# Sorting 128 x 1568 edge keys in place of 128 x 2048, with each stage of exchanges over all columns, in a two-layer graph network

## What was changed

The keys fill 1568 columns (200,704 places for 200,000 edges). They are loaded so that 128 neighbours of the final order lie over the partitions of one column: exchanges within 128 neighbours are done "down" a turned layout of 13 x 128 = 1664 columns, the others "across" the 1568 columns of a straight layout, where a width that is no power of two leaves short rests and lone columns that are copied. There are again 171 stages, 105 down and 66 across, and 22 turns in four banks, the last bank short. Each stage runs over all columns at once and waits for the stage before; only the first and last stage next to a turn go bank by bank, and the sign changes are folded into the first stage after a turn. The sorted keys are then brought from the turned layout into rows by way of DRAM, and so are the indices and the counts on their way back. Beside the sort: 24 slabs of the scatter in `describe_edges` in place of 22; the encoder's layer norm with batch-norm statistics and ScalarE; and the end of `running_maximum` takes the runs that cross partitions into the node maxima by a product with a mask instead of a read and write in DRAM, splits the last slab in quarters, and holds what was `finish`.

```diff
-COLS = 2048
...
+COLS = 1568
+GROUPS = -(-COLS // P)
+WIDE = GROUPS * P
+TAIL_COLS = COLS - (GROUPS - 1) * P
...
-HOLDING = -(-EDGES // COLS)
...
-BLOCK_WORDS = BLOCKS + BLOCKS // 2
...
-SHARE = 22
+SHARE = 24
...
+            def down(bit, mirrored=False):
+                def stage(src, dst, lo, hi):
...
-                    a, b = slice(low * BANK, (low + 1) * BANK), slice(high * BANK, (high + 1) * BANK)
-                    done(v.tensor_tensor(dst[:, a], src[:, a], src[:, b][:, turn], ALU.min))
-                    done(v.tensor_tensor(dst[:, b][:, turn], src[:, a], src[:, b][:, turn], ALU.max))
+                    done(v.tensor_tensor(d[:, :, 0, :], s[:, :, 0, :], s[:, :, 1, turn], ALU.min))
+                    done(v.tensor_tensor(d[:, :, 1, turn], s[:, :, 0, :], s[:, :, 1, turn], ALU.max))
+                return stage
+            def across(bit):
+                def stage(src, dst, lo, hi):
+                    e = 1 << bit
+                    full = (hi - lo) // (2 * e) * 2 * e
+                    if full:
+                        s = src[:, lo:lo + full].rearrange("p (g t e) -> p g t e", t=2, e=e)
+                        d = dst[:, lo:lo + full].rearrange("p (g t e) -> p g t e", t=2, e=e)
+                        done(v.tensor_tensor(d[:, :, 0, :], s[:, :, 0, :], s[:, :, 1, :], ALU.min))
+                        done(v.tensor_tensor(d[:, :, 1, :], s[:, :, 0, :], s[:, :, 1, :], ALU.max))
+                    a, pairs = lo + full, max(hi - lo - full - e, 0)
+                    if pairs:
+                        x, y = slice(a, a + pairs), slice(a + e, a + e + pairs)
+                        done(v.tensor_tensor(dst[:, x], src[:, x], src[:, y], ALU.min))
+                        done(v.tensor_tensor(dst[:, y], src[:, x], src[:, y], ALU.max))
+                    lone = slice(a + pairs, min(a + e, hi))
+                    if lone.stop > lone.start:
+                        done(v.tensor_copy(dst[:, lone], src[:, lone]))
+                return stage
...
+            def signed_pair(ds, ss, negated):
+                for d, op in zip(ds, (ALU.min, ALU.max)):
+                    done(v.scalar_tensor_tensor(out=d, in0=ss[negated], scalar=-1.0, in1=ss[1 - negated], op0=ALU.mult, op1=op))
+            def signed_lone(dst, src, columns, bit):
+                factor = -1.0 if turns_over(bit, columns.start) == 0 else 1.0
+                done(v.tensor_scalar(dst[:, columns], src[:, columns], factor, None, ALU.mult))
+            def signed(bit):
+                def stage(src, dst, lo, hi):
+                    e = 1 << bit
+                    a = lo
+                    if lo % (4 * e) == 0 and hi - lo >= 4 * e:
+                        a = lo + (hi - lo) // (4 * e) * 4 * e
+                        s = src[:, lo:a].rearrange("p (g u t e) -> p g u t e", u=2, t=2, e=e)
+                        d = dst[:, lo:a].rearrange("p (g u t e) -> p g u t e", u=2, t=2, e=e)
+                        for u in range(2):
+                            signed_pair([d[:, :, u, t, :] for t in range(2)], [s[:, :, u, t, :] for t in range(2)],
+                                        turns_over(bit, lo + u * 2 * e))
+                    while a < hi:
+                        end = min(a + 2 * e, hi)
+                        pairs = max(end - a - e, 0)
+                        if pairs:
+                            at = [slice(a, a + pairs), slice(a + e, a + e + pairs)]
+                            signed_pair([dst[:, x] for x in at], [src[:, x] for x in at], turns_over(bit, a))
+                        if pairs < min(e, end - a):
+                            signed_lone(dst, src, slice(a + pairs, min(a + e, end)), bit)
+                        a = end
+                return stage
...
+            def over_top(src, dst, turn):
+                bit, e = COL_BITS - 1, 1 << (COL_BITS - 1)
+                pairs = COLS - e
+                whole = slice(0, BANK)
+                dve.wait_ge(turned_sbuf.sem, BANKS * turn + 2)
+                signed_lone(dst, src, slice(pairs, e), bit)
+                for at, bank in ((slice(0, BANK), 2), (slice(BANK, pairs), 3)):
+                    there = slice(at.start + e, at.stop + e)
+                    dve.wait_ge(turned_sbuf.sem, BANKS * turn + bank + 1)
+                    signed_pair([dst[:, at], dst[:, there]], [src[:, at], src[:, there]], turns_over(bit, 0))
                 ready[:] = [keys_step.value] * BANKS
...
+            def within(buffers, stages, width, turn=None, first_by_side=False):
+                for at, stage in enumerate(stages):
+                    src, dst = buffers[at % 2], buffers[(at + 1) % 2]
+                    first, last = at == 0 and turn is not None, at == len(stages) - 1
+                    if first and first_by_side:
+                        for lo, hi in ((0, 2 * BANK), (2 * BANK, width)):
+                            dve.wait_ge(turned_sbuf.sem, BANKS * turn + -(-hi // BANK))
+                            stage(src, dst, lo, hi)
+                        ready[:] = [keys_step.value] * BANKS
+                    elif first or last:
+                        if not first:
+                            dve.wait_ge(keys_step.sem, max(ready))
+                        for b in range(BANKS):
+                            if first:
+                                dve.wait_ge(turned_sbuf.sem, BANKS * turn + b + 1)
+                            stage(src, dst, b * BANK, min((b + 1) * BANK, width))
+                            ready[b] = keys_step.value
+                    else:
+                        dve.wait_ge(keys_step.sem, max(ready))
+                        stage(src, dst, 0, width)
+                        ready[:] = [keys_step.value] * BANKS
+            v.memset(raw[:, :, (GROUPS - 1) * P:], 0).then_inc(tail_set, 1)
             dve.wait_ge(iota_done, 1)
-            for b in range(PART_BITS):
...
-            done(v.tensor_scalar(keys_a[:], keys_b[:], signs[:, 0:1], None, ALU.mult))
...
+            both = [turned[:], turned_b[:]]
             first = []
-            for phase in range(1, COL_BITS):
-                first += [by_bit(phase - 1, mirrored=phase > 1)] + [by_bit(bit) for bit in range(phase - 2, -1, -1)]
-            within(buffers, first, split_last=False)
-            if len(first) % 2:
-                buffers.reverse()
-            over_top(buffers, mirrored=True)
-            buffers.reverse()
             for phase in range(1, PART_BITS + 1):
-                within(buffers, [by_bit(bit) for bit in range(COL_BITS - 2, -1, -1)] + [change_signs(phase)])
...
+                first += [down(phase - 1, mirrored=phase > 1)] + [down(bit) for bit in range(phase - 2, -1, -1)]
+            assert len(first) % 2 == 0
+            within(both, first, WIDE)
+            handoffs.append(list(ready))
+            for top in range(COL_BITS):
+                flat = [straight[0][:], straight[1][:]]
+                rest = [across(bit) for bit in range(top - 1, -1, -1)]
+                if top == COL_BITS - 1:
+                    over_top(flat[0], flat[1], 2 * top)
+                    within(flat[::-1], rest, COLS)
+                else:
+                    within(flat, [signed(top)] + rest, COLS, turn=2 * top, first_by_side=1 << top == BANK)
                 handoffs.append(list(ready))
-                within(turned_buffers, [by_bit(bit) for bit in range(phase - 1, -1, -1)], turns=2 * phase - 2)
+                within(both, [down(bit) for bit in range(PART_BITS - 1, -1, -1)], WIDE, turn=2 * top + 1)
                 handoffs.append(list(ready))
-                buffers = [keys_a[:], keys_b[:]]
-                over_top(buffers, mirrored=False, turns=2 * phase - 1)
-                buffers.reverse()
-            within(buffers, [by_bit(bit) for bit in range(COL_BITS - 2, -1, -1)])
...
+            for turn in range(TURNS):
+                top = turn // 2
+                if turn % 2 == 0:
+                    src = turned if top == 0 else turned_b
...
                 for bank in range(BANKS):
                     pe.wait_ge(keys_step.sem, handoffs[turn][bank])
                     if turn:
                         pe.wait_ge(turned_sbuf.sem, BANKS * (turn - 1) + bank + 1)
-                    for c in range(4 * bank, 4 * bank + 4):
-                        mm = nc.tensor.transpose(psum_keys[:, c * P:(c + 1) * P], src[:, c * P:(c + 1) * P], ident[:])
+                    for g in range(4 * bank, min(4 * bank + 4, GROUPS)):
+                        held = P if g < GROUPS - 1 else TAIL_COLS
+                        if turn % 2 == 0:
+                            mm = nc.tensor.transpose(psum_keys[:, g * P:g * P + held], src[:held, g * P:(g + 1) * P],
+                                                     ident[:held, :held])
+                        else:
+                            mm = nc.tensor.transpose(psum_keys[:held, g * P:(g + 1) * P], src[:, g * P:g * P + held], ident[:])
                     mm.then_inc(*turned_psum.add())
...
```

(188 more changed lines are left out.)

253 lines of the change are left out of this document (116 added, 137 removed).

## The computation

```python
def step(h, w):                                  # layer 0, five times
    m = h @ w
    agg = jax.ops.segment_sum(m[src], dst, num_segments=n_nodes)
    ...                                          # GRU on agg and h
h = jnp.maximum(_layernorm(x), 0.0)
x = x + _L0_gnn_ref(h, edge_index, ...)          # here src, dst as given
h = jnp.maximum(_layernorm(x), 0.0)

hw = jnp.einsum('ni,rio->rno', h, weight)        # layer 1, 8 relations and self
msg = hw[rel, src] + bias[rel]
agg = jax.ops.segment_max(msg, dst, num_segments=n)
agg = jnp.where((in_deg > 0)[:, None], agg, 0.0)
x = x + relu(hw[-1] + agg + bias[-1])
```

## Where the time went without the edit

| | |
|---|---|
| time, median of 3 runs | 5902.78 us (5896.24 to 5904.13) |
| time of the profiled execution | 5902.37 us |
| span in the profile | 5900.6 us |
| PE, DVE, ACT, POOL busy | 2146.7, 1892.8, 362.2, 3078.5 us |
| DVE busy from 0 to 480 us | 460.7 us |
| L121 POOL, scatter of the counts, x1568 | 1529.7 us busy, 490.5 us idle before, 477.7 of it issue |
| L1163 PE, first step's product with counts_window | 289.3 us busy, 770.8 us idle before, all on DMA counts_window<-scratch_counts |
| L1588 POOL, gather from the table, x1568 | 1490.2 us busy |

### One profiled run, no edit

The page is one execution under the profiler, slowest core; times in us unless marked ns, Lnnn a source line. Parts: engine busy times, 40 slices in busy tenths (PEclk is TensorE's granted clock), DMA queues, the critical chain, the costliest instruction groups (busy, mean ns, idle before and its releaser), DMA issues. The chain is left out here.

```text
span 5900.6 us, 31232 instructions
## 1 busy us (share of the span) xinstructions
PE 2146.7 (36%) x9792; PEld 1092.5 (19%) x9792; DVE 1892.8 (32%) x3515; ACT 362.2 (6%) x562; POOL 3078.5 (52%) x3203
## 2 busy tenths in 40 slices
PE   0113542302233546789999999800000000000000
PEld 0112530101111222344444444400000000000000
DVE  9999972100000001122111122532222322322322
ACT  0110001100000000012111122100000000000000
POOL 0005777777777777700000000077777777777775
PEclk9655556656666778999999999955555555555555
DMA  9401000101111323446777766533333333333332
GB/s 413 189 0 29 0 0 22 44 0 48 51 55 58 106 90 116 146 97 211 246 227 237 231 222 219 201 101 104 102 108 103 102 109 102 102 109 102 102 109 83
DMA packets 512074, 693.06 MB, mean 117 GB/s; under 512 B 107493, under 2 KB 450790, under 8 KB 498774
## 3 DMA queue, kind: packets, MB, share of 16 engines
q1 hardware_dynamic: 409974, 584.87, 28.9%
q0 software_dynamic: 101984, 106.70, 6.9%
HBM read 472.55 MB, written 218.80 MB: 117 GB/s over the span
## 5 line engine op out<-in xcount | busy, mean ns | idle before, releaser
L1588 POOL DMA_INDIRECT gathered<-scratch_table,late_parts x1568 | 1490.2, 950 | 1798.9 <-ACTq L1549 1321.4
L121 POOL DMA_INDIRECT scratch_counts<-cells x1568 | 1529.7, 976 | 490.5 <-issue 477.7
L1631 DVE SCALAR_TENSOR_TENSOR best<-best,cap_slots,gathered 128x128 f32<-128x128 f32 x1568 | 555.0, 354 | 1352.4 <-DMA gathered<-scratch_table,late_parts 1300.2
L1667 PE MATMUL banks<-identity,all_through_spread 128*128 128x128 f32 x1 | 0.4, 448 | 1964.0 <-DVE all_through_spread L1642 1964.0
L1437 DVE SCALAR_TENSOR_TENSOR difference<-banks,packed,gate_r 128x512 f32<-128x512 f32 (+1 forms) x65 | 46.8, 720 | 1746.5 <-ACT gate_z L1293 1746.4
L1163 PE MATMUL banks<-counts_window,m_parts 128*128 128x512 f16 (+1 forms) x1274 | 289.3, 393 | 770.8 <-DMA counts_window<-scratch_counts 770.8
L1056 PE MATMUL banks<-counts_window,m_parts 128*128 128x512 f16 (+1 forms) x2548 | 536.1, 369 | 4.0 <-DMA counts_window<-scratch_counts 3.1
L1667 PEld LDWEIGHTS banks<-identity,all_through_spread 128*128 128x128 f32 x1 | 0.2, 183 | 1964.2 <-issue 1964.2
L1163 PE MATMUL banks<-counts_window,late_parts 128*128 128x512 f16 (+1 forms) x1274 | 289.5, 388 | 82.3 <-DMA counts_window<-scratch_counts 63.0
L1163 PEld LDWEIGHTS banks<-counts_window,m_parts 128*128 128x128 f16 x1274 | 126.2, 103 | 934.3 <-issue 792.5
L1056 PEld LDWEIGHTS banks<-counts_window,m_parts 128*128 128x128 f16 x2548 | 243.4, 99 | 293.9 <-issue 34.2
(11 more groups left out here) (247 smaller groups left out, 2200.1 us busy)
## 6 DMA issues: line engine op xcount, KB each, us to landing
counts_window<-scratch_counts SPq DMA_DIRECT2D x48, 3200.0 KB, 11.6
counts_window<-scratch_counts SPq DMA_DIRECT2D x48, 3072.0 KB, 11.3
scratch_maxima<-best SPq DMA_DIRECT2D x98, 1024.0 KB, 4.1
scratch_counts<-zeros SPq DMA_DIRECT2D x13, 6272.0 KB, 51.3
counts_window<-scratch_counts SPq DMA_DIRECT2D x55, 512.0 KB, 6.0
scratch_counts<-cells POOLq DMA_INDIRECT x1568
scratch_table<-counts_window SPq DMA_DIRECT2D x49, 512.0 KB, 2.6
gathered<-scratch_table,late_parts POOLq DMA_INDIRECT x1568, 2.5
```

The lines of the kernel that those rows point to most:

```text
L121: nc.gpsimd.indirect_dma_start(out=dram["counts"], out_offset=bass.IndirectOffsetOnAxis(ap=indices[:, s, j:j + 1], axis=0), in_=counts[:, ...
L1588: nc.gpsimd.indirect_dma_start(out=rows[:, slot, j, :], out_offset=None, in_=dram["table"], in_offset=bass.IndirectOffsetOnAxis(ap=mem["ta ...
L1631: v.scalar_tensor_tensor(out=best[:, slot, j, :], in0=before, scalar=cap_slots[:, slot, j:j + 1], in1=rows[:, slot, j, :], op0=ALU.min, op ...
```

## Timing with the edit

The kernel now needs 1.6% less time.

The change took the kernel from 5903.45 us (5896.24 to 5906.45) to 5807.84 us (5805.01 to 5810.38), a ratio of 0.984 (0.9823 to 0.9857), 95.6 us sooner. The forecast had been 5831 us.

What follows compares the result with a forecast made beforehand. The path was taken as VectorE's sort, GpSimd's scatter, then later steps and gathers. An earlier scatter start (52 us) and shorter tail (20 us) gave 5902.8 - 52 - 20 = 5831 us, range 5811 to 5852.

Steps and rivals of the forecast that it cites:

- the norm and the two slabs more lie beside the scatter and give nothing: Encoder's layer norm and added first-block slabs, beside GpSimd's scatter: claimed to gain nothing in time.
- Sort: Sort on VectorE: stages 356 us where about 425 before; ends 62 us sooner, near 397 us instead of 459.
- Exposed turns: Turns in the sort: 22 may expose about 0.8 us each, against some 9 us in all before.
- From the sort to the scatter: Stretch from sort's end to first scatter, 30.8 us before: net 10 us lost, scatter starting some 52 us sooner.
- narrower rows: Between sort and scatter: narrower rows save 5 us.
- the trips: Between sort and scatter: trips over DRAM for keys, indices and counts add about 15 us.
- Tail: Last gather to first of node maxima: 30.0 us becomes 8 to 9, less 2 for added maxima: 20 us gained.
- quarters and no mending in DRAM: In the tail: these bring last gather to first of node maxima from 30.0 us to 8 to 9.
- the two ways of doing a stage as equal: Sort stage over 2048 columns: 2.41 us as it was, about 2.4 forecast bank by bank.

## Review

### Why the prediction was wrong

**The main cause.** The kernel is 95.6 us faster (5903.45 to 5807.84 us). In the traces 55.4 us of it is the earlier start of the scatter (490.24 to 434.83 us), and that comes from a narrower sort: it was done 74.1 us sooner, with 171 stages over 1664 or 1568 columns in place of 2048 (2.00 us a stage over 1664 columns, 2.41 over 2048), while the way back by DRAM gave up 18.7 us. No run changed the width alone; the other way of doing the stages, over all columns at once, was tried against two sides in both kernels and leaves the sort 5 to 9 us longer. Some 17 us is the encoder's new layer norm, 6.5 us a shorter pause of GpSimd between two blocks, and 18 us the shorter tail. 55.4 + 17 + 6.5 + 18 = 97. Between the two traces the span fell by 91.9 us: 5.8 us more were gained between the last scatter and the first gather, and 4 us by slower scatters and 7.5 by slower gathers were lost.

**The step that failed: "the norm and the two slabs more lie beside the scatter and give nothing".** The prediction took the norm for work of VectorE that GpSimd's scatter covers. In fact it held the scatter up. In the kernel before, three scatters that started during the norm's tensor_tensor instructions of 6.69 us took 7.37, 6.42 and 6.52 us where the others around them took 0.96; each ended 0.83 us after the VectorE instruction. The tensor_reduce instructions, just as long but with one input, held nothing up. With the new norm alone in the kernel before, the time fell by 16.9 us (5883.9 against 5900.84, ratio 0.9953 to 0.9981); with the old norm put back into the kernel after, the three long scatters came back and 13 us of the gain went (the two ratios' intervals overlap, but the scatter lasted 12 us longer in the trace). As the scatter lies on the path, each held microsecond reached the end. The Trainium skill, page "SBUF — State Buffer", section "SBUF: two separate sides", states such a lock: a VectorE instruction that runs in a mode with both ports, or that has two inputs in SBUF while the GpSimd instruction reads SBUF, and GpSimd shut each other out for the whole instruction. The traces agree, by those 6.42 to 7.37 us: the tensor_tensor instructions have two inputs in SBUF, and the scatter takes its counts and places from SBUF. The trace of the kernel before showed it before the change was timed, in the longest of the scatter instructions; the prediction rested on their sum, 1529.7 us for 1568, which hides three long ones.

**The two slabs more.** With 22 slabs in the first block GpSimd paused 12.8 us before it went on, with 24 slabs 6.27 us, in four traces of either kind. What differs is a DRAIN that GpSimd runs at the end of the block, 10.51 against 3.97 us. The kernel after with 22 slabs took 5812.32 us, 88.5 us under the kernel before instead of 95.6 (here too the intervals of the two ratios overlap). The prediction had nothing for this. These two together, 17.4 and 6.5 us, are the 24 us by which 71.8 us, the forecast gain, fell short of 95.6. That they fit so well is in part luck, for the other differences cancel: 3 us more at the start of the scatter, 2 less in the tail, 6 less from the first scatter to the last gather once norm and pause are counted apart, and 4 by which the medians lie further apart than the two traces.

**Sort: right in kind, 12 us too small.** The cost of a stage was right: 2.00 us measured over 1664 columns, 2.0 forecast, and from packed keys to sorted keys 369.5 us where the stages and turns had been put at 374. What was mis-sized was the sort before, from its rows: it took 441.5 us where stages, sign changes and waits had been put at 434. It also starts 2.1 us sooner, packing included. Exposed turns had been put at 17.6 us for 22 turns; VectorE's waits for ScalarE there sum to 8.0 us.

**From the sort to the scatter: 49.4 us, 41 forecast.** From the issue of the write to the first use of what was read, the trip by DRAM took 11.0 us for the keys, and 15.5 us for indices and counts together (8.8 until the indices were used, 6.7 more until the counts were). If narrower rows saved the 5 us that the forecast gave them (an estimate, which no run measured alone), 18.7 us more in all means that the trips added about 24 us, where 15 had been forecast. So the scatter started 55.4 us sooner where 52 had been forecast: a sort 12 us better and trips 9 us worse.

**Tail: 18.3 us, 20 forecast.** From the last gather to the first of node maxima passed 7.2 us in place of 30.0. Of the 30.0 us, 9.35 were another DRAIN of GpSimd (from 5818.2), at the end of `running_maximum`; it went because `finish` now stands in the same block, a reason that the forecast, with its quarters and no mending in DRAM, did not name. The stretch behind grew by 4.5 us, where 2 had been allowed: seven more VectorE instructions stand ahead of the last store (1.9 us for the last batch), and the 49 gathers of node maxima took 65.9 us from first start to last in place of 63.4.

**One pass over all columns.** The forecast had the two ways of doing a stage as equal, 2.41 us against 2.40 at 2048 columns. This holds: with two sides put back into the kernel after, a stage still costs 2.00 us, but VectorE's waits at turns fall from 8.0 to 1.0 us and the sort is done 8.9 us sooner (5793.8 us in all, 107.0 under its kernel before). With one pass in the kernel before the waits rose from 8.5 to 14.5 us, the sort was done 5.3 us later and the time rose to 5911.79 us (ratio 1.0002 to 1.0021). So the gain comes from fewer columns, and one pass gives part of it back. The waits tell why: the second side's stage fills the time in which the first side is turned.

**What stays open.** Why GpSimd's DRAIN is shorter behind 24 slabs than behind 22. And 5.8 us (8.5 in a second trace) less between the last scatter and the first gather: traces with the old sort have 1318 to 1324 us there, traces with the new one 1313 to 1317, and no run separates a cause.

### What to carry to other kernels

When GpSimd's indirect DMAs are the path, look at the longest of them and not at their mean, and at what VectorE ran in those moments: a long tensor_tensor with both inputs in SBUF costs the path nearly its full length, however far from the path it seems. Beside such a path, give that work to short instructions, or to forms that leave GpSimd alone in the trace, even where VectorE itself has time to spare. Look also at the pauses of that engine where one block of the program ends and the next begins: here they were DRAINs of 4 to 10.5 us, and one that lay on the path went when two blocks were made one. A stage done in one pass costs the same as on two sides a stage apart when columns are many (0.13 us of waiting against two starts of 0.07 us); what decides is whether the other side covers a hand-over to another engine.

### What the runs showed of the hardware

- An fp32 tensor_tensor of VectorE with its inputs in SBUF (6.69 us) holds an indirect DMA of GpSimd until 0.83 us after its end (nine cases in three traces); a tensor_reduce (6.69 us) does not, nor do the batch-norm instructions, and nor do the 98 comparisons of 2.28 us that read one input from PSUM (no scatter beside them took over 1.3 us). A tensor_scalar of 6272 fp32 columns from SBUF to SBUF (3.49 us, the mask in the first slabs of the gather) does, until 0.12 us after its end: one gather took 3.62 us.
- GpSimd's DRAIN at the end of a block with indirect scatters took 10.51 us behind 352 of them and 3.97 us behind 384, in four traces each, though the last had landed before it began; other engines started the next block only after it.
- VectorE instructions that do not need each other overlap by 0.09 us (0.69 us long, 0.60 apart), those that do start 0.10 to 0.13 us later. The Trainium skill, page "VectorE: DVE Perf Modes", section "The DRAIN you can't avoid", measures no cost for a semaphore between chained copies; here, where the instructions without a wait do not need each other, the start of the next comes 0.60 us after the last, and 0.73 us after it with a wait for the instruction just ahead (512 columns); for this case the measurement decides.
- GpSimd's indirect DMAs differ by some 3 ns each between executions of the same program (967 and 964 ns, 955 and 952), which is about 10 us for 3136 of them.
